# Time mixing pipelined over token blocks, with the gated product on VectorE

### What does this kernel compute?

```python
xx = jnp.pad(x, ((0, 0), (1, 0), (0, 0)))[:, :-1]
xk = x * time_mix_k + xx * (1.0 - time_mix_k)      # the same for xv, xr
...
k = jnp.einsum('btc,dc->btd', xk, Wk)
v = jnp.einsum('btc,dc->btd', xv, Wv)
sr = jax.nn.sigmoid(jnp.einsum('btc,dc->btd', xr, Wr))
w = -jnp.exp(time_decay)
rwkv = sr * _wkv(w, time_first, k, v)   # decaying sums over time of exp(k) * v and of exp(k)
return jnp.einsum('btd,cd->btc', rwkv, Wo)
```

### What was edited?

Scaling and interpolation of channel group j now run nine units ahead of the recurrence (AHEAD), one group for each unit, with two buffers of XK. ScalarE copies each turned tile into an SBUF tile XT with one more column for the last token of the block before, and the interpolation reads XT in one operation of 512 columns. The gated product goes from GpSimd to VectorE, two units late. The rows are loaded into an eight-tile ring X2R, and a second time into ROWS for the residual: five tiles once three blocks are projected, the other eleven after the last projection. The weights of two channel groups (KVR) are loaded ahead of the stage, the others after the rows of the first block. AB has one buffer, MX four instead of six.

```diff
+        self.R = Mem()
+        with ExitStack() as a:
+            self.R.XK = [sb(f"XK{i}", [128, 3 * NC * 512], BF16, a)[:].rearrange("p (i c t) -> p i c t", i=3, c=NC)
+                         for i in range(2)]
+            self.R.XT = sb("XT", [128, NC * 513], F32, a)[:].rearrange("p (c t) -> p c t", c=NC)
...
+            m.X2R = [sb(f"X2R{i}", [128, D], F32, a)[:] for i in range(8)]
...
-            m.MX = [sb(f"MX{i}", [128, 512], F32, a)[:] for i in range(4)]
-            m.AB = [sb(f"AB{i}", [128, 2 * 513], F32, a)[:].rearrange("p (i t) -> p i t", i=2) for i in range(2)]
+            m.AB = sb("AB", [128, 2 * 513], F32, a)[:].rearrange("p (i t) -> p i t", i=2)
-            m.MX += [sb(f"MX{i}", [128, 512], F32, a)[:] for i in (4, 5)]
+            m.MX = [sb(f"MX{i}", [128, 512], F32, a)[:] for i in range(NMX)]
-            m.CAR = sb("CAR", [128, 2 * NC], F32, a)[:].rearrange("p (b c) -> p b c", b=2)
-            for c in (0, 1, 2, 3):
+            for c in (2, 3, 0, 1):
...
             if n == 0:
                 e.wait_ge(s.x_bias, biased_before(t))
+            else:
+                e.wait_ge(s[f"res{residual_group(t)}_in"], 16 * RESIDUAL_TILES[residual_group(t)])
             e.scalar_tensor_tensor(k.ROWS[:, t, 0:D], k.PAIR[t % 3], 1.0, k.ROWS[:, t, 0:D], ALU.mult, ALU.add,
...
     load_w2(7)
+    if n == 0:
+        e.wait_ge(s.up_mm, FC)
+        load_kvr(e, k, 0)
+        load_kvr(e, k, 1)
     e.wait_ge(s.slot_id, 4 * n + 4)
...
 def mix_sync(e, k):
-    s = k.s
+    s, m = k.s, k.R
     e.wait_ge(s.back0, 16 * NS // 2)
     e.wait_ge(s.back1, 16 * NS // 2)
     rows = k.X2.rearrange("(t p) d -> t p d", p=128)
     for t in range(NT):
-        e.dma_start(out=k.ROWS[:, t, 0:D], in_=rows[t]).then_inc(s[f"xr{t // 4}_in"], 16)
+        if t >= 8 and t % 4 == 0:
+            e.wait_ge(s.tt_mm, NC * (t // 4 - 1))
+        e.dma_start(out=m.X2R[t % 8], in_=rows[t]).then_inc(s[f"xr{t // 4}_in"], 16)
+    for t in range(NT):
+        if t == 0:
+            e.wait_ge(s.pr_mm, 3 * 3 * NC)
+        if t == 5:
+            e.wait_ge(s.pr_mm, 3 * NU)
+            e.wait_ge(s.lerp, 3 * NU)
+            e.wait_ge(s.mx_done, 3 * NU)
+        e.dma_start(out=k.ROWS[:, t, 0:D], in_=rows[t]).then_inc(s[f"res{residual_group(t)}_in"], 16)
+def residual_group(t):
+    return 0 if t < 5 else t // 4
+RESIDUAL_TILES = (5, 3, 4, 4)
+def load_kvr(e, k, c):
+    for i, w in enumerate((k.ktd, k.vtd, k.rtd)):
+        e.dma_start(out=k.R.KVR[c][:, i * 1024:(i + 1) * 1024],
+                    in_=w[:, c * 1024:(c + 1) * 1024]).then_inc(k.s[f"kvr{c}_in"], 16)
 def mix_gpsimd(e, k):
     s, m = k.s, k.R
-    e.wait_ge(s.dn_mm, NS)
-    for c in range(NC):
-        for i, w in enumerate((k.ktd, k.vtd, k.rtd)):
-            e.dma_start(out=m.KVR[c][:, i * 1024:(i + 1) * 1024],
-                        in_=w[:, c * 1024:(c + 1) * 1024]).then_inc(s[f"kvr{c}_in"], 16)
+    e.wait_ge(s.xr0_in, 16 + 64)
+    for c in range(2, NC):
+        load_kvr(e, k, c)
     ot = k.otd.rearrange("p (c g m) -> p c g m", g=2, m=512)
-    def gated(u0, u1):
...
-    gated(0, NU - 8)
-    e.wait_ge(s.pr_mm, 3 * (NU - 6))
+    e.wait_ge(s.pr_mm, 3 * (NU - 4))
     e.dma_start(out=m.OT[0].rearrange("p (c m) -> p c m", m=512), in_=ot[:, :, 0]).then_inc(s.wo0_in, 16)
-    gated(NU - 8, NU - 6)
-    e.wait_ge(s.pr_mm, 3 * (NU - 4))
+    e.wait_ge(s.pr_mm, 3 * (NU - 3))
     e.dma_start(out=m.OT[1].rearrange("p (c m) -> p c m", m=512), in_=ot[:, :, 1]).then_inc(s.wo1_in, 16)
-    gated(NU - 6, NU)
     e.wait_ge(s.pr_mm, 3 * NU)
     for g in range(4):
         e.dma_start(out=k.W1A[g], in_=k.w1d[1][g]).then_inc(s[f"w1_{g}_in"], 16)
+AHEAD = NC + 1
 def mix_tensor(e, k):
     s, m, P = k.s, k.R, k.P
     e.wait_ge(s.sl_z, NS)
     free = (s.ek, s.ekv, s.er)
-    for blk in range(NTT):
-        e.wait_ge(s[f"xr{blk}_in"], 16 + 64)
-        for c in range(NC):
...
+    def scaled(j):
+        c = j % NC
+        xt = m.XT[:, c, :]
+        if j >= NC:
+            e.wait_ge(s.lerp, 3 * (j - NC) + 3)
+            e.activation(xt[:, 0:1], xt[:, 512:513], AF.Identity).then_inc(s.carry, 1)
+            e.wait_ge(s.carry, j - NC + 1)
+        e.wait_ge(s.tt_mm, j + 1)
+        e.activation(xt[:, 1:513], P[4 + j % 2], AF.Identity).then_inc(s.xt_ev, 1)
+        e.wait_ge(s.xt_ev, j + 1)
+        for i in range(3):
+            q = 3 * j + i
+            if q >= NMX:
+                e.wait_ge(s.lerp, q - NMX + 1)
+            e.activation(m.MX[q % NMX], xt[:, 1:513], AF.Identity,
+                         scale=k.CP[:, 72 + 8 * i + c:73 + 8 * i + c]).then_inc(s.mx_done, 1)
     def inverse(u):
         e.wait_ge(s.rcp_a, u + 1)
         e.activation(x, x, AF.Exp, scale=-1.0).then_inc(s.rcp, 1)
-    for u in range(NU):
-        if u % NC == 0:
-            scaled(u // NC)
+    def keys(u):
         e.wait_ge(s.pr_mm, 3 * u + 1)
         if u >= 3:
             e.wait_ge(s.rwk, u - 2)
         e.activation(m.EE[u % 3][:, 1, :], P[u % 2], AF.Exp).then_inc(s.ek, 1)
+    for j in range(AHEAD):
+        scaled(j)
+    keys(0)
+    for u in range(NU):
         e.wait_ge(s.pr_mm, 3 * u + 3)
         if u >= 2:
             e.wait_ge(s.den, u - 1)
         e.activation(m.ER[u % 2], P[6 + u % 2], AF.Exp, scale=-1.0).then_inc(s.er, 1)
+        if u + AHEAD < NU:
+            scaled(u + AHEAD)
+        if u + 1 < NU:
+            keys(u + 1)
         if u >= 1:
             inverse(u - 1)
     inverse(NU - 1)
     ch = Tally(s.chain, 0)
     e.wait_ge(s.dn_mm, NS)
     e.memset(m.CAB, 0.0).then_inc(s.mix_set, 1)
-    e.memset(m.CAR, 0.0).then_inc(s.mix_set, 1)
+    e.memset(m.XT[:, :, 0], 0.0).then_inc(s.mix_set, 1)
     e.tensor_scalar(m.OMK, k.CP[:, 72:96], -1.0, 1.0, ALU.mult, ALU.add).then_inc(s.mix_set, 1)
     e.wait_ge(s.mix_set, 3)
     e.wait_ge(s.dec_a, 3)
-    def lerps(blk):
...
+    def lerps(j):
+        blk, c = j // NC, j % NC
+        if blk >= 2:
+            e.wait_ge(s.pr_mm, 3 * NC * (blk - 1))
+        if blk >= 1:
+            e.wait_ge(s.carry, j - NC + 1)
+        for i in range(3):
+            q = 3 * j + i
+            e.wait_ge(s.mx_done, q + 1)
+            e.scalar_tensor_tensor(m.XK[blk % 2][:, i, c, :], m.XT[:, c, 0:512],
+                                   m.OMK[:, 8 * i + c:8 * i + c + 1], m.MX[q % NMX],
+                                   ALU.mult, ALU.add).then_inc(s.lerp, 1)
     def product(u):
         e.wait_ge(s.pr_mm, 3 * u + 2)
         e.wait_ge(s.ek, u + 1)
         ee = m.EE[u % 3]
-        if u >= 3:
-            e.wait_ge(s.rwk, u - 2)
         e.tensor_tensor(ee[:, 0, :], ee[:, 1, :], P[2 + u % 2], ALU.mult).then_inc(s.ekv, 1)
     def chain(u):
         c = u % NC
-        ee, ab = m.EE[u % 3], m.AB[u % 2]
+        ee, ab = m.EE[u % 3], m.AB
         decay = m.DCOL[:, c:c + 1].to_broadcast([128, 512])
-        c0 = ch.inc(e.tensor_copy(ab[:, :, 0], m.CAB[:, c, :]))
+        if u >= 1:
+            e.wait_ge(s.chain, 3 * u)
+        ch.inc(e.tensor_copy(ab[:, :, 0], m.CAB[:, c, :]))
         e.tensor_tensor_scan(ab[:, 1, 1:513], decay, ee[:, 1, :], m.CAB[:, c, 1:2], ALU.mult, ALU.add)
         e.wait_ge(s.ekv, u + 1)
         c1 = ch.inc(e.tensor_tensor_scan(ab[:, 0, 1:513], decay, ee[:, 0, :], m.CAB[:, c, 0:1], ALU.mult, ALU.add))
         e.wait_ge(s.chain, c2)
         e.scalar_tensor_tensor(ee[:, 1, :], m.ER[u % 2], 1.0, ee[:, 1, :], ALU.add, ALU.mult).then_inc(s.den, 1)
+    def gated(u):
+        blk, c = u // NC, u % NC
+        e.wait_ge(s.rcp, u + 1)
+        ee = m.EE[u % 3]
+        at = c * T + blk * 512
+        e.tensor_tensor(m.RWK[:, at:at + 512], ee[:, 0, :], ee[:, 1, :], ALU.mult).then_inc(s.rwk, 1)
+    for j in range(AHEAD):
+        lerps(j)
     for u in range(NU):
-        if u % NC == 0:
-            lerps(u // NC)
-            if u > 0:
-                chain(u - 1)
         product(u)
-        if u % NC > 0:
+        if u > 1:
+            gated(u - 2)
+        if u > 0:
             chain(u - 1)
+        if u + AHEAD < NU:
+            lerps(u + AHEAD)
     chain(NU - 1)
+    gated(NU - 2)
+    gated(NU - 1)
```

More of the change, by code:

```diff
@@ L30 @@
 NX = 5
+NMX = 4
 TABLES = 329
@@ L58 @@
     "kvr0_in kvr1_in kvr2_in kvr3_in kvr4_in kvr5_in kvr6_in kvr7_in dec_a mix_set "
-    "tt_mm mx_done lerp pr_mm ek er ekv chain den rcp_a rcp rwk "
+    "res0_in res1_in res2_in res3_in xt_ev carry tt_mm mx_done lerp pr_mm ek er ekv chain den rcp_a rcp rwk "
 ).split()
@@ L162, in allocate @@
         with ExitStack() as a:
-            m = self.R = Mem()
-            m.XK = sb("XK", [128, 3 * NC * 512], BF16, a)[:].rearrange("p (i c t) -> p i c t", i=3, c=NC)
-            m.MX = [sb(f"MX{i}", [128, 512], F32, a)[:] for i in range(4)]
+            m = self.R
+            m.X2R = [sb(f"X2R{i}", [128, D], F32, a)[:] for i in range(8)]
         self.XBA = sb("XB", [128, NC * T], BF16)
@@ L1031, in mix_sync @@
     for t in range(NT):
-        e.dma_start(out=k.ROWS[:, t, 0:D], in_=rows[t]).then_inc(s[f"xr{t // 4}_in"], 16)
```

(50 more changed lines are left out.)

### Where does the old version spend its time?

One profiled execution on the slowest core, in us unless ns is written; L12 is line 12 of the kernel. 1 busy time (PEld: TensorE's weight loads), 2 busy tenths in 40 slices (PEclk: granted clock), 3 DMA queues, 4 the chain that ended last, 5 costly groups with the idle time before them and its releaser, 6 DMA issues.

```text
span 1631.1 us, 19385 instructions; the slowest of 8 cores (1611.9 to 1631.1 us)
## 1 busy us (share of the span) xinstructions
PE 1248.0 (77%) x5937; PEld 518.9 (32%) x5937; DVE 691.1 (42%) x1524; ACT 774.5 (47%) x1201; POOL 175.4 (11%) x182
## 2 busy tenths in 40 slices
PE   3999888878888672899997193939385472899996
PEld 1433222222222231444443141414142131444443
DVE  0433333353333596200221367777776696100121
ACT  4357788858888583233122234343332582233122
POOL 1000300040000101200011201111112001200110
PEclk9999899989998896899998596968688795999998
DMA  9303000120008455993111950000030954992110
GB/s 150 53 14 91 1 13 14 49 69 13 1 16 140 151 204 168 220 154 53 52 53 39 231 130 1 1 1 1 0 46 15 230 206 164 216 160 44 52 52 39
DMA packets 39555, 134.85 MB, mean 83 GB/s; under 512 B 3873, under 2 KB 10657, under 8 KB 34848
## 3 DMA queue, kind: packets, MB, share of 16 engines
q0 software_dynamic: 24096, 79.83, 25.2%
q1 hardware_dynamic: 15360, 53.79, 9.2%
HBM read 146.06 MB, written 42.07 MB: 115 GB/s over the span
## 4 chain that ended last, share of the span: by engine, by line
PE 56%; DVE 15%; issue 12%; ACT 9%; DMA 6%; POOL 1%; ACTq 0%; DVEq 0%; SPq 0%; POOLq 0%
PE SL L919 10%; PE SL L906 8%; PE CX L370 8%; PE P L330 6%; PE SL L352 5%; PE CX L906 4%; PE P L336 3%; PE CX L919 3%; DVE EE L1185 2%; DVE AB L1182 2%; DVE AB L1180 2%; DMA WV<-Wvh 2%; PE SL L594 2%; DVE XK L1163 2%; DMA WR<-wr_row 1%
## 5 line engine op out<-in xcount | busy, mean ns | idle before, releaser
L429 ACT ACTIVATE PBt<-SL 128x1024 bf16<-128x1024 f32 x200 | 169.4, 891 | 47.4 <-PE SL L352 45.4
L330 PE MATMUL P<-XB,WQK 128*128 128x512 bf16 x512 | 158.3, 398 | 22.0 <-DMA XB<-xT 22.0
L426 ACT ACTIVATE PBt<-SL,BSP 128x512 bf16<-128x512 f32 (+1 forms) x240 | 131.1, 625 | 89.4 <-PE SL L352 88.8
L919 PE MATMUL SL<-W2A,Hs 128*128 128x512 bf16 x768 | 166.7, 379 | 2.9 <-ACT Hs L1005 2.9
L352 PE MATMUL SL<-QK 64*128 64x512 bf16 (+3 forms) x640 | 118.9, 367 | 44.8 <-ACT PBt L429 26.7
L906 PE MATMUL SL<-XST,W1A 128*128 128x512 bf16 x640 | 141.4, 379 | 0.0
L1089 PE MATMUL SL<-XK,KVR 128*128 128x512 bf16 x512 | 126.5, 402 | 12.8 <-ACT EE L1128 12.2
L1076 PE MATMUL CX<-IDF,ROWS 128*128 128x128 f32 x128 | 31.2, 398 | 129.4 <-DVE XK L1163 96.4
L919 PEld LDWEIGHTS SL<-W2A,Hs 128*128 128x128 bf16 x768 | 75.0, 98 | 94.0 <-issue 3.9
L370 PE MATMUL CX<-PBt,VTHI 128*128 128x512 bf16 (+3 forms) x320 | 90.8, 368 | 11.9 <-DVE PBt L489 6.9
L1010 ACT ACTIVATE JS<-XP 128x1024 bf16<-128x1024 f32 x16 | 16.9, 1057 | 169.9 <-DVE XP L981 169.9
(11 more groups left out here) (173 smaller groups left out, 1883.0 us busy)
## 6 DMA issues: line engine op xcount, KB each, us to landing
X<-ROWS SPq DMA_DIRECT2D x32, 516.0 KB, 2.7
W1A<-W1g POOLq DMA_DIRECT2D x16, 1024.0 KB, 10.8
W2A<-W2g POOLq DMA_DIRECT2D x16, 1024.0 KB, 15.7
X<-TWICE SPq DMA_DIRECT2D x16, 512.0 KB, 2.7
ROWS<-X SPq DMA_DIRECT2D x16, 512.0 KB, 29.9
y<-TWICE SPq DMA_DIRECT2D x16, 512.0 KB, 3.0
XB<-xT POOLq DMA_DIRECT2D x4, 1024.0 KB, 37.8
ROWS<-xrows SPq DMA_DIRECT2D x2, 2048.0 KB, 13.8
```

Source lines behind the costliest of these rows:

```text
L330: mm = e.matmul(out, k.WQK[:, w0:w0 + 128], k.XB[c][:, tt * 512:tt * 512 + 512], start=(c == 0), stop=(c == NC - 1))
L426: ac = e.activation(pb[:, i * 512 + lo:(i + 1) * 512], sl[:, i * 512 + lo:(i + 1) * 512], AF.Exp, scale=0.125, bias=k.BSP[:, b:b + 1])
L429: ac = e.activation(pb.rearrange("p (a b) -> p a b", a=2)[:, :, lo:512], sl.rearrange("p (a b) -> p a b", a=2)[:, :, lo:512], AF.Exp, scal ...
L919: mm = e.matmul(k.PAIR[i % 3][:, half * 512:half * 512 + 512], m.H[:, f * NSEL + i * 128:f * NSEL + i * 128 + 128], k.W2A[:, f * D + half ...
```

### How fast was the old version?

| what | value |
|---|---|
| time, median of 3 (lowest, highest) | 1633.33 us (1631.51, 1673.3) |
| the profiled execution: its time, its span | 1632.85 us, 1631.1 us |
| spans of the 8 cores | 1611.9 to 1631.1 us |
| PE, DVE, ACT, POOL busy, share of the span | 77%, 42%, 47%, 11% |
| the chain that ended last, share by engine | PE 56%, DVE 15%, issue 12%, ACT 9%, DMA 6%, POOL 1% |

### What was predicted before the run?

VectorE was taken to bound the time-mixing stage, falling from 342 to 296 us (gain 46); plus 11 for earlier rows, minus 14 for the WR load, net 43 us: 1590 us predicted, 1573 to 1612 us 8 times in 10.

### What happened to the run time?

The edit saved 4.1% of the run time.

| | before | after |
|---|---|---|
| time, median (lowest, highest) | 1632.68 us (1631.51, 1673.3) | 1562.65 us (1558.89, 1577.52) |
| ratio, with its 95% interval | | 0.959 (0.9513 to 0.9668) |
| DVE busy, share of the span | 42% | 44% |
| granted clock of TensorE, median of the cores of each die | 0.893 and 0.894 | 0.916 and 0.918 |

A forecast was written before the change was run, and what follows sets the result against it.

The forecast's parts named there:

- The path: Time-mixing stage: VectorE sets the pace, ScalarE fits into 8.4 us a unit, TensorE holds its full 2.4 GHz clock.
- the landing of the rows: Start of the stage: with only two weight groups loaded, and earlier, 20.2 us falls to 9, a gain of 11.
- The fear that the gaps would halve the clock: Rival: gaps in each unit drop TensorE to 1.2 GHz, about 11.5 us a unit, about 1655 us; chance of slower 0.07.
- One reading on the way: Interpolation phases before the change: VectorE waits 53.0 us in all for ScalarE's scaled copies.
- the 342 us: Stage before the change, first rows landing at 919.2 to 1261.1 us: 32 units at 10.7 us each.
- the price of a unit: VectorE's work per interleaved unit, from scans, wide step, half-width operations, interpolations and copies: 8.4 us, for 23 units.
- the first block: Start of the interleaved stage: the first product comes about 33 us after the first transpose.
- The last nine units and the drain: End of the stage: 9 units without interpolations at about 7 us each, then a drain of 7 us.
- The load of the router's weights: End of the stage: 11 residual tiles queue ahead of the WR load, which already takes 13.2 us; another 14 us.
- the product's move to VectorE: Recurrence: the gated product adds about 0.69 us to VectorE, priced as L1172.

### Why was the prediction right in its direction and wrong in its size?

**What made the kernel faster.** VectorE sets the pace of the stage, and it idles less. On the slowest core, from the first transpose to the load of the router's weights, the stretch fell from 341.7 to 275.5 us while VectorE's work stayed the same (246.1 and 247.6 us); its idle time fell from 95.5 to 27.9. The work is the same because the product that moved to VectorE is paid for by the one-column interpolations that are gone. The idle time is filled in the main by the interleaving: interpolation of a later channel group on VectorE between two units of the recurrence. With the two smaller parts of the change alone, ScalarE's new order and the product on VectorE, the stage took 347.7 us; interleaving with its buffers and the new loads bring the other 64.5, down to 283.2. Of these 10.4 are rows that land sooner, some 16 are the shorter interpolation, and 37 are idle time. No run has the interleaving without its buffers and its one-operation interpolation. The largest wait, 55.2 us for the exponentials of the keys, can go in two ways: ScalarE's order alone removes it, and with ScalarE's old order put back into the changed kernel it returns in nine of 32 units only, and the stage takes 294.9 us.

**The path was right.** The prediction had VectorE set the pace, ScalarE fit in and TensorE keep near its full clock. In the middle of the changed stage VectorE is busy for 97% of the time, ScalarE for 11.8 to 13.1 us of 20, and TensorE was granted 0.91 to 1.00 of its full clock; all three hold. So does the landing of the rows: forecast from 20.2 to 9 us, measured on the mean of the cores from 19.0 to 7.9. The fear that the gaps would halve the clock did not come about.

**One reading on the way was wrong.** The prediction had VectorE wait 53.0 us for ScalarE's scaled copies in the interpolation phases. VectorE's waits in the kernel before, between 920 and 1260 us (us in total, times, longest):

```profile
DVE XK L1160 <- ACT MX L1111: 53.0, 16, 32.0
```

The longest, 32.0 us, runs from 890.6 to 922.5 us: VectorE waits there for the first rows, which land at 919.2, so 28.7 us of it lie ahead of the 342 us that the prediction priced. The waits inside the interpolation phases were the other 21.0 us. The sum did not use the 53.0, so the forecast was not moved by it.

**The step that failed is the price of a unit: 8.4 us forecast, 7.89 measured.** The prediction added mean durations of VectorE's operations. But an operation that does not depend on the one before starts 0.08 us before that one ends; the eleven durations add up to 8.45 us in the changed kernel too, in a unit that lasts 7.89. Over the units with interpolation, from the first product to the twenty-fourth, that and two shorter units at the start make 179 us instead of 193. Reading the distance from start to start would have avoided it: the chain of waits before the change already gave each scan 1.19 us, not 1.27 (start us, length us, what):

```profile
959.29 1.19 DVE AB L1180
960.47 1.19 DVE AB L1182
961.85 1.27 DVE EE L1185
```

**The second mis-sized term is the first block.** The first product was put 33 us after the first transpose, without a working, and came after 26.9 (898.97 to 925.84); in the kernel before the distance was 26.4 (919.38 to 945.82). The interpolations of the first groups follow each other at 2.6 us each. The last nine units and the drain took 69 us for 70 forecast. So the pipelined stage, counted from the first transpose, was 275 us for 296 forecast; that is 21 of the 27 us that the forecast was short.

**The other terms.** The load of the router's weights was priced 14 us longer for the residual rows on its queue, and became 9.3 us longer. The cause is right, and its size too: loaded ahead of the rows it took 8.8 us instead of 23.3, so the rows cost it 14.5. What the prediction missed is that the load without the rows became shorter than its 14.0 us. In the kernel before, the next stage's first weights (W1) were issued at 1260.55 us, behind GpSimd's last product and together with this load; with the product on VectorE they go out 23 us ahead of it. In the kernel before with ScalarE's order alone the load took 14.3 us, and with the product's move besides 6.5. Yet with the load put ahead of the rows the kernel took 1562.96 us, so that reordering won nothing. The stage began 5.5 us earlier on the mean of the cores; that is not shown to come from the change, since three kernels that differ from the one before only inside the stage began it at 886.6 to 892.4 us, against 890.9 before and 885.4 after. What lies behind the load grew by 1.9 us.

**What the prediction did not see.** It took the product's move to VectorE as a cost of 0.69 us a unit and gave GpSimd no price. The move is a cost: with the product back on GpSimd the changed kernel takes 1555.91 us, its stage 7.7 us less. But it is a small one, 0.12 us in a unit with interpolation, since on GpSimd the product stands in VectorE's way: a two-column copy takes 0.64 instead of 0.16 us beside it. Most of the 7.7 us lie in the last nine units, where the product on VectorE waits for ScalarE (8.6 us in all). Nor did it see that ScalarE's order, inverse ahead of the next unit's keys, made the whole wait of 55.2 us. With only that order changed the stage falls by 30.2 us, and by 56.7 with GpSimd's product cut to a sixteenth besides: in the kernel before, VectorE's wait had hidden the product on GpSimd, and with the wait gone the second scan stretched from 1.26 to 1.95 us on the mean.

That agrees with the Trainium skill, "SBUF — State Buffer", section "Who interferes with whom": a VectorE instruction with two inputs in SBUF contends with a GpSimd instruction that reads SBUF, and the second to issue blocks. In the trace of the kernel before with ScalarE's order alone changed, a scan, which reads two SBUF tiles, starts 0.2 us after GpSimd's product and ends 1.09 us behind it, 2.23 us long. The product with V, whose other input is in PSUM, keeps its 0.68 us beside GpSimd. The copy has one input, so the rule on two inputs does not cover its wait; why it waits was not isolated.

### What carries over to other kernels?

Where two phases alternate and an engine waits for another one in each, price the interleaved stage by that engine's distance from start to start, not by the sum of durations: here 7.89 against 8.45 us a unit. Look at the longest wait in a total before giving the total a cause: here 32.0 of 53.0 us were the wait for the first rows. Ask what a wait hides before removing it: GpSimd's product cost VectorE nothing while VectorE waited, and 26.5 us of the stage as soon as ScalarE's order alone had removed the wait. And ask of each wait whether the order of one program makes it; changing ScalarE's order alone took 30 of the stage's 361 us.

### What was not expected of the hardware?

A scan of VectorE over 512 columns took 1.26 us alone and 2.23 us when it came up 0.2 us after the start of a GpSimd product of 1.34 us; with that product cut to 32 columns it took 1.26 us again. In the changed kernel with the product put back on GpSimd, a copy of two columns took 0.64 instead of 0.16 us and ended with GpSimd's product, and that product itself, 1.27 us in a wait of VectorE in the kernel before, took 1.53 us.
